# The tail of a small language model on eight cores: one more output half added by GpSimd, one left in PSUM, eight unread products around the down projection

## The chip, the cores and the metric

The kernel runs on the 8 cores of one Trainium2 chip (two dies of four cores). Each core computes one of the eight sequences (256 tokens) alone; the weights go to all cores and no core waits for another. The metric is the device time of the slowest core, in microseconds (us), the median of several runs.

## The reference, cut to what matters

```python
h = tok(x)                                    # four gathered rows of W and a bias per token, [8, 256, 1024]
h = h + attn(layernorm(h))                    # 4 layers of width 128, long convolution and MLP
h = h + ffn(layernorm(h))

def ffn(x):                                   # H = 1024, I = 512
    qg, sg = dynamic_quant(x, inv_gate);  qu, su = dynamic_quant(x, inv_up)
    inter = silu(quant_gemm(qg, sg, w_gate, s_wgate)) * quant_gemm(qu, su, w_up, s_wup)
    qi, si = dynamic_quant(clip(inter, -10, 10), inv_inter)
    return (qi @ w_down.T) * si * s_wdown[None, :]
```

The change lies in the last two lines: the down product, its two scales, and the sum with `h`.

## The kernel before, in words

Each core has its 256 tokens as two tiles (`t` = 0, 1) of 128 tokens, one token to a partition. Every engine has its own instruction list in program order, written out by hand; semaphores are the only tie between them, and an engine that waits holds up all that stands behind it on its list. After the tower, the feed-forward part runs for both tiles, interleaved. Its end, which is all that the change touches, goes like this:

- TensorE (PE) makes the gate and up products (`product`, L713), then for each tile `turn_inter` (L721: four transposes of the quantised intermediate, `ixs`), and `down` (L730: two halves of 512 output columns, four products each, into the PSUM banks `PAIR_DOWN[t] + h`). The last products before `turn_inter(0)` are those of tile 1.
- ScalarE (ACT) rounds tile 0's intermediate (`quantise_inter`, L433) and copies the transposes back out of PSUM in two pieces (`copy_inter`, L428, into `qi_t`). VectorE (DVE) rounds tile 1's (L1151).
- VectorE multiplies each half by the token's scale `qis` and the column scales `s_d` (`output_scaled`, L1155), from PSUM into `od`, an SBUF tile that the profile calls `part`, as it does `oo`.
- Each half then needs `h0` added, into `oo`. `POOL_HALVES = (2, 0)` says how many halves of each tile GpSimd (POOL) adds (`add_out`, L314); the rest is VectorE's (`output_added`, L1160): both halves of tile 1.
- The sync engine's queue (SPq, L245) stores the four halves in the order (0,0), (0,1), (1,0), (1,1), written here as (tile, half). Each store waits for its own add: `oo_done` where GpSimd adds, `o2_done` where VectorE does. It issues none out of order.

`keep_warm(n)` (L633) issues n products of 512 columns into bank 0 that nobody reads. Before the change it is called three times, all of them ahead of or among the gate and up products.

Of the kernel before, what the change touches and what calls it, by code (L numbers as in the profile page):

```python
# [9 lines left out]
ALU = mybir.AluOpType  # L10
# [22 lines left out]
def tower_kernel(nc, d, out):  # L33
# [28 lines left out]
    with ctx:  # L62
        def sb(name, shape, dt=F32):
            return ctx.enter_context(nc.sbuf_tensor(name, shape, dt))
# [4 lines left out]
        psum = ctx.enter_context(nc.psum_tensor("psum", [P, 8, HALF], F32))  # L69
# [47 lines left out]
        h0 = sb("h0", [P, TILES, V])  # L117
# [17 lines left out]
        od, oo = ([part[t][m] for t in TILE] for m in (2, 3))  # L135
        q_t = [[sb(f"q_t_{m}_{t}", [P, V], BF16) for t in TILE] for m in range(2)]
        amax, qs, qr = (sb(n, [P, TILES, 2]) for n in ("amax", "qs", "qr"))
        imax, qis, qir = (sb(n, [P, TILES, 1]) for n in ("imax", "qis", "qir"))
# [20 lines left out]
        PAIR_DOWN = (6, 2)  # L159
# [4 lines left out]
        def halves(bank):  # L164

            return psum[:, bank, 0:HALF // 2].bitcast(F16)

        def rounded_halves(x, k):

            return x.bitcast(F16).rearrange("p (n two) -> p n two", two=2)[:, k * P:(k + 1) * P, 0]  # L170

        def half(x, h):
            return x[:, h * HALF:(h + 1) * HALF]
# [18 lines left out]
        def s(name, t=None):  # L192
            return S[name] if t is None else S[name, t]
# [6 lines left out]
        def spread_rows(name, n):  # L200
            return d[name].rearrange("(a n) -> a n", a=1).to_broadcast([P, n])

        POOL_HALVES = (2, 0)
        LAG = 1

        FIRST_STEADY = 2
# [14 lines left out]
        def _(sp):  # L221
# [19 lines left out]
            for t in TILE:  # L241
                for h in range(2):
                    sp.wait_ge(s("oo_done", t), h + 1) if h < POOL_HALVES[t] \
                        else sp.wait_ge(s("o2_done", t), h - POOL_HALVES[t] + 1)
                    sp.dma_start(out[t * P:(t + 1) * P, h * HALF:(h + 1) * HALF], half(oo[t][:, :], h))\  # L245
# [6 lines left out]
        def _(pool):  # L252
# [58 lines left out]
            def add_out(t):  # L311
                for h in range(POOL_HALVES[t]):
                    pool.wait_ge(s("od_done", t), h + 1)
                    g.tensor_tensor(half(oo[t][:, :], h), half(od[t][:, :], h), half(h0[:, t, :], h), ALU.add)\  # L314
                        .then_inc(s("oo_done", t), 1)

            _, (t_last, l_last) = phases(LAST_SLOT)
            rstd(t_last, ln_mlp(l_last))
            rstd(0, LN_LAST)
# [8 lines left out]
        def _(act):  # L328
# [49 lines left out]
            for k, (bank, _, at, n) in enumerate(weight_groups):  # L378
                act.wait_ge(s("lnw_turned"), k + 1)
                last = a.copy(ln_w[:, at:at + n, :], psum[:, bank, 0:n * C].rearrange("p (n c) -> p n c", n=n))  # L380
                last.then_inc(s("lnw_copied"), 1)
# [49 lines left out]
            def quantise_inter(t):  # L431
                act.wait_ge(s("inter_step", t), 6)
                a.activation(ixs[:, t, :], ixs[:, t, :], ACT.Identity, bias=round_up, scale=qir[:, t, :])\  # L433
                    .then_inc(s("i_rounded", t), 1)

            _, m = phases(LAST_SLOT)
            last_input(0)
            mlp_input(*m)
# [29 lines left out]
        def _(pe):  # L468
# [237 lines left out]
            def product(t, m, h):  # L706

                if h == 0:

                    pe.wait_ge(s("h1_copied", t), m + 1)  # L710
                pe.wait_ge(s("copied", t), 2 * m + h + 1)
                for k in range(h * KV // 2, (h + 1) * KV // 2):
                    last = t_.matmul(psum[:, (BANK_UP if m else BANK_GATE)[t], :], q_t[m][t][:, k * P:(k + 1) * P],  # L713
                                     (wu if m else wg)[:, k, :], start=(k == 0), stop=(k == KV - 1))
                if h:
                    last.then_inc(s("up_done" if m else "gate_done", t), 1)

            def turn_inter(t):
                pe.wait_ge(s("i_rounded", t), 1)
                for k in range(KI):  # L720
                    last = t_.transpose(halves(BANK_INTER[t])[:, k * P:(k + 1) * P], rounded_halves(ixs[:, t, :], k),  # L721
                                        ident_half[:, :])
                last.then_inc(s("turned_i", t), 1)

            def down(t, h):

                for k in range(KI):
                    if h == 0 and k % 2 == 0:
                        pe.wait_ge(s("copied_i", t), k // 2 + 1)
                    last = t_.matmul(psum[:, PAIR_DOWN[t] + h, :], qi_t[:, t, k * P:(k + 1) * P],  # L730
                                     wd[:, k, h * HALF:(h + 1) * HALF], start=(k == 0), stop=(k == KI - 1))
                last.then_inc(s("down_done", t), 1)
# [35 lines left out]
            product(1, 1, 0)  # L768
            product(1, 1, 1)
            pe.wait_ge(s("loaded_wd"), 16)  # L770
            turn_inter(0)
            down(0, 0)
            down(0, 1)
            turn_inter(1)
            down(1, 0)
            down(1, 1)

# [2 lines left out]
        def _(dve):  # L780
            v = nc.vector
            tt, ts = v.tensor_tensor, v.tensor_scalar
# [369 lines left out]

            def output_scaled(t, h):
                dve.wait_ge(s("down_done", t), h + 1)
                v.scalar_tensor_tensor(half(od[t][:, :], h), psum[:, PAIR_DOWN[t] + h, :], qis[:, t, :],  # L1155
                                       half(s_d[:, :], h), ALU.mult, ALU.mult).then_inc(s("od_done", t), 1)

            def output_added(t, h):
                dve.wait_ge(s("od_done", t), h + 1)
                tt(half(oo[t][:, :], h), half(od[t][:, :], h), half(h0[:, t, :], h), ALU.add)\  # L1160
                    .then_inc(s("o2_done", t), 1)

            _, m = phases(LAST_SLOT)
# [50 lines left out]
            for t in TILE:  # L1214
                for h in range(2):
                    output_scaled(t, h)

            for h in range(2):
                output_added(1, h)


# [54 lines left out]
```

## Time and profile before

| | |
|---|---|
| median of 3 runs | 110.8 us (110.76 to 111.85) |
| the profiled execution | 110.71 us, span 108.6 us on its slowest core |
| spans of cores 0 to 7 | 108.6, 108.6, 108.4, 107.7, 107.9, 106.8, 108.6, 107.4 us |
| busy in the span (core 6) | PE 87.5 us (81%), DVE 83.8 us (77%), ACT 37.3 us (34%), POOL 31.4 us (29%) |
| last chain of work (core 6) | PE 41%, DVE 35%, ACT 10%, issue 4%, DMA 3%, POOL 3% |

The span runs from a core's first instruction to its last; 2.1 us of the profiled execution's time lie outside it. All times in this text are counted from the start of each core's own span. The busy shares are averages over stages that differ much, and say little of the last ten microseconds. In a timeline a row may merge several instructions: "x8" is eight of them, and the duration is that of all eight. The granted clock is 1.00 where TensorE runs at 2.4 GHz and 0.50 where it runs at 1.2 GHz.

### The profile page before, as it was taken

What the parts mean: (1) busy time and instruction counts of PE and PEld (TensorE: products, weight loads), DVE (VectorE), ACT (ScalarE), POOL (GpSimd) and SP (SyncE); (2) the same over time, 40 slices, a digit from 0 to 9 for tenths busy, and PEclk for the clock granted to TensorE, in tenths of its full rate; (3) what the DMA queues carried; (4) which work ended last, traced back from release to release, by engine and by line L of the source; (5) the groups of instructions that cost most, each with busy time, mean ns of one, the idle gap of its engine ahead of it and who ended that gap; (6) DMA issues with size and microseconds to landing.
All of it is one profiled execution on the core that took longest, in us unless ns stands there. A gap on an engine that the chain in (4) does not pass through costs nothing.

```text
span 108.6 us, 1517 instructions; the slowest of 8 cores (106.8 to 108.6 us)
## 1 busy us (share of the span) xinstructions
PE 87.5 (81%) x496; PEld 58.8 (54%) x496; DVE 83.8 (77%) x295; ACT 37.3 (34%) x79; POOL 31.4 (29%) x51
## 2 busy tenths in 40 slices
PE   0099999989798988898989898999887859838730
PEld 0037845745595767786868686867534325313300
DVE  5789996989987568657867696725899997999490
ACT  1455400501400304031312223112845999652300
POOL 4670633221024238423241514212206000000800
PEclk9999999999999999999999999999999999997699
DMA  3479999868999997899999900000000000000045
GB/s 33 125 187 256 311 313 278 288 174 201 223 104 261 350 318 235 139 151 184 175 166 175 166 12 0 6 0 0 0 0 0 0 0 0 0 0 9 12 181 193
DMA packets 5770, 14.20 MB, mean 131 GB/s; under 512 B 1537, under 2 KB 1793, under 8 KB 5378
## 3 DMA queue, kind: packets, MB, share of 16 engines
q0 software_dynamic: 1584, 7.34, 31.0%
q1 hardware_dynamic: 3888, 6.72, 22.1%
q10 hardware_dynamic: 290, 0.04, 0.5%
q8 instruction: 4, 0.07, 0.2%
q14 instruction: 4, 0.03, 0.1%
HBM read 16.17 MB, written 1.05 MB: 158 GB/s over the span
## 4 chain that ended last, share of the span: by engine, by line
PE 41%; DVE 35%; ACT 10%; issue 4%; DMA 3%; POOL 3%; ACTq 1%; DVEq 1%
PE psum L535 6%; PE psum L489 5%; PE psum L730 5%; PE psum L553 4%; PE psum L642 4%; PE psum L694 4%; DVE ur L950 4%; PE psum L482 3%; DVE st_row L903 3%; DMA tok_row<-in_rows 3%; DVE mv L908 3%; POOL rs L265 3%; DVE ui L953 2%; DVE amax L1098 2%; DVE rdiag L919 2%
## 5 line engine op out<-in xcount | busy, mean ns | idle before, releaser
L265 POOL TENSOR_TENSOR rs<-mv,half_exp 128x1 f32<-128x1 f32 x22 | 13.2, 609 | 36.9 <-DVE mv L908 36.9
L535 PE MATMUL psum<-rdiag,n 128*128 128x128 f32 x36 | 8.5, 323 | 3.5 <-DVE rdiag L919 3.2
L589 PE MATMUL psum<-w,hid 128*128 128x128 f32 x64 | 10.2, 287 | 0.0
L256 POOL DMA_INDIRECT part<-in_tok_table,tok_rows x8 | 7.8, 974 | 7.8 <-DMA part<-in_tok_table,tok_rows 5.2
L489 PE MATMUL psum<-part,ident 128*128 128x512 f32 x20 | 9.5, 614 | 0.0
L343 ACT COPY z<-psum 128x128 f32<-128x128 f32 x8 | 2.1, 265 | 21.0 <-PE psum L535 21.0
L576 PE MATMUL psum<-z,w 128*128 128x128 f32 x64 | 9.0, 284 | 0.4 <-ACT z L343 0.4
L535 PEld LDWEIGHTS psum<-rdiag,n 128*128 128x128 f32 x36 | 5.3, 188 | 7.4 <-DVE rdiag L919 7.4
L589 PEld LDWEIGHTS psum<-w,hid 128*128 128x128 f32 x64 | 8.2, 191 | 1.4 <-ACT hid L348 1.4
L576 PEld LDWEIGHTS psum<-z,w 128*128 128x128 f32 x64 | 7.8, 191 | 1.2 <-ACT z L343 0.5
L903 DVE BATCH_NORM_STATS2 st_row<-psum 128x6 f32<-128x128 f32 x16 | 4.7, 296 | 4.7 <-PE psum L589 2.6
L482 PE MATMUL psum<-tok_row,ones_row 1*128 1x512 f32 x4 | 3.7, 1085 | 5.3 <-DMA tok_row<-in_rows 5.3
L348 ACT ACTIVATE hid<-psum 128x256 f32<-128x256 f32 x16 | 6.1, 384 | 5.2 <-PE psum L576 4.7
L314 POOL TENSOR_TENSOR part<-part,h 128x512 f32<-128x512 f32 x2 | 2.5, 1268 | 17.1 <-DVE part L1155 17.1
L269 POOL TENSOR_TENSOR sy<-y,rot 128x128 f32<-128x128 f32 x8 | 4.4, 547 | 9.6 <-ACT y L339 8.3
L943 DVE TENSOR_TENSOR cy<-y,rot 128x128 f32<-128x128 f32 x8 | 2.3, 292 | 5.7 <-ACT y L339 5.7
L489 PEld LDWEIGHTS psum<-part,ident 128*128 128x128 f32 x20 | 3.9, 205 | 3.8 <-issue 3.6
L730 PE MATMUL psum<-wd,qi_t 128*128 128x512 bf16 x16 | 4.9, 461 | 1.1 <-ACT qi_t L428 1.1
L339 ACT ACTIVATE y<-psum 128x128 f32<-128x128 f32 x8 | 2.2, 277 | 9.9 <-PE psum L535 9.9
L919 DVE TENSOR_SCALAR rdiag<-ident,rs 128x128 f32<-128x128 f32 x18 | 5.0, 283 | 0.7 <-POOL rs L265 0.7
L530 PE MATMUL psum<-cols,ident 128*128 128x128 f32 x32 | 5.5, 288 | 0.0
L412 ACT ACTIVATE part<-part,small,qr 128x1024 f32<-128x1024 f32 x4 | 5.0, 1242 | 1.4 <-DVE qr L1108 1.4
(161 smaller groups left out, 196.9 us busy)
## 6 DMA issues: line engine op xcount, KB each, us to landing
w<-in_w SPq DMA_DIRECT2D x8, 256.0 KB, 5.6
wg<-in_wg POOLq DMA_DIRECT2D x1, 1024.0 KB, 9.8
wu<-in_wu POOLq DMA_DIRECT2D x1, 1024.0 KB, 16.5
wd<-in_wd POOLq DMA_DIRECT2D x1, 1024.0 KB, 21.3
out<-part SPq DMA_DIRECT2D x4, 256.0 KB, 2.1
win<-in_win SPq DMA_DIRECT2D x1, 512.0 KB
wout<-in_wout SPq DMA_DIRECT2D x1, 512.0 KB, 12.6
inv_g<-in_inv_gate SPq DMA_DIRECT2D x1, 512.0 KB, 11.3
```

Of the source, the lines that this page charges most:

```text
L256: g.indirect_dma_start(part[t][k][:, :], None, d["tok_table"].rearrange("k r v -> (k r) v"), bass.IndirectOffsetOnAxis(ap=tok_rows[:, t * ...
L265: g.tensor_tensor(rs[:, t, :], mv[:, t, 1:2], half_exp[:, 0:1], ALU.pow).then_inc(s("ln_rstd", t), 1)
L348: a.activation(hid[:, t, h * 2 * P:(h + 1) * 2 * P], psum[:, BANK_W1 + h, 0:2 * P], ACT.Silu).then_inc(s("hid_done", t), 1)
L482: t_.matmul(psum[:, PAIR_FIRST[t] + h, :], ones_row[:, :], half(tok_row[:, :], h), start=True, stop=False, skip_group_check=True)
L489: last = t_.matmul(psum[:, PAIR_FIRST[t] + h, :], ident[:, :], half(part[t][k][:, :], h), start=start, stop=stop, skip_group_check=True)
L530: t_.matmul(psum[:, bank, 0:P], ident[:, :], bias.to_broadcast([P, P]), start=True, stop=False, skip_group_check=True)
L535: return t_.matmul(psum[:, bank, 0:P], src[:, t, :], rdiag[:, t, :], start=False, stop=True, skip_group_check=True)
L576: last = t_.matmul(psum[:, BANK_W1 + k // 2, k % 2 * P:(k % 2 + 1) * P], w1[:, l, k * P:(k + 1) * P], z[:, t, :], start=False, stop=True, ...
L589: last = t_.matmul(residual(t), hid[:, t, k * P:(k + 1) * P], w2[:, l, k, :], start=False, stop=(l == LAYERS - 1 and k == KF - 1), skip_gr ...
L730: last = t_.matmul(psum[:, PAIR_DOWN[t] + h, :], qi_t[:, t, k * P:(k + 1) * P], wd[:, k, h * HALF:(h + 1) * HALF], start=(k == 0), stop=(k ...
L903: v.bn_stats(st_row[:, t, 0:2, :], src).then_inc(s("ln_stats", t), 1)
L919: ts(rdiag[:, t, :], ident[:, :], rs[:, t, :], None, ALU.mult).then_inc(s(done, t), 1)
```

## The change

Three edits, all at the end of the program:

1. `POOL_HALVES` becomes `(2, 1)`: GpSimd adds (1,0) too, after its two of tile 0, and the store of (1,0) waits for GpSimd.
2. VectorE's scaled (1,1) is written back into the PSUM bank it was read from, and the add of (1,1) reads it there.
3. Eight more products that nobody reads: four ahead of `turn_inter(0)`, two ahead of each tile's `down`.

```diff
-        POOL_HALVES = (2, 0)
+        POOL_HALVES = (2, 1)
@@ TensorE
             pe.wait_ge(s("loaded_wd"), 16)
+            keep_warm(4)
             turn_inter(0)
+            keep_warm(2)
             down(0, 0)
             down(0, 1)
             turn_inter(1)
+            keep_warm(2)
             down(1, 0)
             down(1, 1)
@@ VectorE
             def output_scaled(t, h):
                 dve.wait_ge(s("down_done", t), h + 1)
-                v.scalar_tensor_tensor(half(od[t][:, :], h), psum[:, PAIR_DOWN[t] + h, :], qis[:, t, :],
+                down_sum = psum[:, PAIR_DOWN[t] + h, :]
+
+                v.scalar_tensor_tensor(half(od[t][:, :], h) if h < POOL_HALVES[t] else down_sum, down_sum, qis[:, t, :],
                                        half(s_d[:, :], h), ALU.mult, ALU.mult).then_inc(s("od_done", t), 1)
             def output_added(t, h):
                 dve.wait_ge(s("od_done", t), h + 1)
-                tt(half(oo[t][:, :], h), half(od[t][:, :], h), half(h0[:, t, :], h), ALU.add)\
+                tt(half(oo[t][:, :], h), psum[:, PAIR_DOWN[t] + h, :], half(h0[:, t, :], h), ALU.add)\
                     .then_inc(s("o2_done", t), 1)
@@
-            for h in range(2):
-                output_added(1, h)
+            output_added(1, 1)
```

On TensorE's list, the end of the program; `wg` stands for the unread products, `ixs` for the transposes, `wd` for the down products:

```order
 L713 MATMUL psum<-wg,q_t_1 128x512 x4
 L713 MATMUL psum<-wu,q_t_1 128x512 x8
+L633 MATMUL psum<-wg 128x512 x4
 L721 MATMUL psum<-ident_half,ixs 128x128 x4
+L633 MATMUL psum<-wg 128x512 x2
 L730 MATMUL psum<-wd,qi_t 128x512 x8
 L721 MATMUL psum<-ident_half,ixs 128x128 x4
+L633 MATMUL psum<-wg 128x512 x2
 L730 MATMUL psum<-wd,qi_t 128x512 x8
```

Eight products came in, and nothing else moved on this engine.

On VectorE's list before, its last instructions (`part_2` is `od`, `part_3` is `oo`):

```order
280 L1151 TENSOR_SCALAR ixs<-ixs,qir,small 128x512
281 L1155 SCALAR_TENSOR_TENSOR part_2<-psum,qis,s_d 128x512 x4
282 L1160 TENSOR_TENSOR part_3<-part_2,h 128x512 x2
283 L62 UNCONDITIONAL_BRANCH
```

The same place after the change:

```order
280 L1154 TENSOR_SCALAR ixs<-ixs,qir,small 128x512
281 L1160 SCALAR_TENSOR_TENSOR part_2<-psum,qis,s_d 128x512 x3
282 L1160 SCALAR_TENSOR_TENSOR psum<-psum,qis,s_d 128x512
283 L1165 TENSOR_TENSOR part_3<-psum,h 128x512
284 L62 UNCONDITIONAL_BRANCH
```

One add left VectorE, and the other one reads PSUM; it stands directly behind the instruction that makes its input. GpSimd's last row is the add of L314, x2 before and x3 after; the store queue's list is the same.

## Rows read from the trace of the kernel before

**Rows 1.** The view of all cores: span in us, mean granted TensorE clock.

```profile
core 0: 108.6 us, clock 0.993
core 1: 108.6 us, clock 0.982
...
core 5: 106.8 us, clock 1.000
core 6: 108.6 us, clock 0.984
```

**Rows 2.** Timeline of TensorE, core 0: start, duration, instruction [idle before it, releaser].

```profile
97.72 0.38 PE L721 MATMUL psum<-ident_half,ixs 128*128 128x128 f16 x4 [1.48 <-ACT ixs L433]
98.67 1.90 PE L730 MATMUL psum<-wd,qi_t 128*128 128x512 bf16 x8 [0.57 <-ACT qi_t L428]
100.77 0.40 PE L721 MATMUL psum<-ident_half,ixs 128*128 128x128 f16 x4 [0.20 <-DVE ixs L1151]
101.73 1.90 PE L730 MATMUL psum<-wd,qi_t 128*128 128x512 bf16 x8 [0.57 <-ACT qi_t L428]
```

**Rows 3.** Timeline of TensorE, core 6, the same stretch.

```profile
98.19 2.71 PE L730 MATMUL psum<-wd,qi_t 128*128 128x512 bf16 x8 [0.57 <-ACT qi_t L428]
100.69 0.63 PE L721 MATMUL psum<-ident_half,ixs 128*128 128x128 f16 x4
101.89 2.20 PE L730 MATMUL psum<-wd,qi_t 128*128 128x512 bf16 x8 [0.57 <-ACT qi_t L428]
```

**Rows 4.** Timeline of TensorE, core 1, the down products of both tiles.

```profile
97.61 3.39 PE L730 MATMUL psum<-wd,qi_t 128*128 128x512 bf16 x8 [0.57 <-ACT qi_t L428]
...
101.98 1.90 PE L730 MATMUL psum<-wd,qi_t 128*128 128x512 bf16 x8 [0.57 <-ACT qi_t L428]
```

**Rows 5.** Timeline of TensorE, core 5, the down products of tile 0.

```profile
97.24 1.90 PE L730 MATMUL psum<-wd,qi_t 128*128 128x512 bf16 x8 [0.57 <-ACT qi_t L428]
```

**Rows 6.** Windows, core 1: stretch, length, PE busy, granted clock, DMA share, GB/s.

```profile
98.00:100.00 2.00, 2.00 (x7) 0.50 0.00 0
```

**Rows 7.** Timeline of VectorE, core 0.

```profile
102.81 1.61 DVE L1155 SCALAR_TENSOR_TENSOR part<-psum,qis,s_d 128x512 f32<-128x512 f32 x2 [0.78 <-PE psum L730]
104.34 1.28 DVE L1160 TENSOR_TENSOR part<-part,h 128x512 f32<-128x512 f32 x2
```

**Rows 8.** Timeline of GpSimd, core 0.

```profile
101.45 2.49 POOL L314 TENSOR_TENSOR part<-part,h 128x512 f32<-128x512 f32 x2 [17.07 <-DVE part L1155]
```

**Rows 9.** Timeline of the store queue, core 0, the issues of (1,0) and (1,1).

```profile
105.05 0.33 SPq L245 DMA_DIRECT2D out<-part  x1
...
105.65 0.33 SPq L245 DMA_DIRECT2D out<-part  x1
```

**Rows 10.** Windows, core 0, the last stores: stretch, length, granted clock, DMA share, GB/s.

```profile
105.92:107.27 1.35, 0.94 1.00 373
107.27:108.60 1.33, 0.50 0.02 5
```

**Rows 11.** Groups by line, core 6: out<-in shapes xcount, then busy us, mean ns, idle before.

```profile
L887 DVE TENSOR_TENSOR h<-part,psum 128x512 f32<-128x512 f32 x4 | 2.7, 686 | 1.1 <-PE psum L489 1.0
...
L1160 DVE TENSOR_TENSOR part<-part,h 128x512 f32<-128x512 f32 x2 | 1.3, 683 | 0.0
```

**Rows 12.** The chain that ended last, core 0: start, duration, what.

```profile
81.55 1.51 PE psum L633 x7
```

**Rows 13.** Timeline of core 6, VectorE and GpSimd side by side in the tower.

```profile
46.65 0.29 DVE L943 TENSOR_TENSOR cy<-y,rot 128x128 f32<-128x128 f32 x1 [0.89 <-ACT y L339]
46.69 0.56 POOL L269 TENSOR_TENSOR sy<-y,rot 128x128 f32<-128x128 f32 x1 [1.25 <-ACT y L339]
```

**Rows 14.** Timeline of core 6: GpSimd's adds, VectorE's scaled halves and adds of tile 1.

```profile
100.98 2.49 POOL L314 TENSOR_TENSOR part<-part,h 128x512 f32<-128x512 f32 x2 [17.08 <-DVE part L1155]
...
103.27 1.61 DVE L1155 SCALAR_TENSOR_TENSOR part<-psum,qis,s_d 128x512 f32<-128x512 f32 x2 [1.58 <-PE psum L730]
104.80 1.28 DVE L1160 TENSOR_TENSOR part<-part,h 128x512 f32<-128x512 f32 x2
```

## The prediction

> **What bounds the kernel now.** I read the view of all cores first, since the metric is the slowest of them. In the profiled execution three cores share the longest span, 108.6 us, and the shortest is 106.8 [rows 1]. The reader is to see that the three did not get there alike. Core 0 has a mean clock of 0.993, cores 1 and 6 have 0.982 and 0.984, and the page's clock row of core 6 dips only in its last slices. So I went to the timeline of TensorE at the end of the program, core by core.
>
> On core 0 tile 0's eight down products take 1.90 us, and from their start to the start of tile 1's it is 101.73 - 98.67 = 3.06 us [rows 2]. Core 5 [rows 5], core 3 and core 7 show the same two numbers within 0.02. On core 1 the same eight products take 3.39 us, and the distance is 101.98 - 97.61 = 4.37 us [rows 4], with a granted clock of 0.50 from 98 to 100 us [rows 6]. Core 6 is between: 2.71 us, 101.89 - 98.19 = 3.70, and its second eight take 2.20 [rows 3]. Cores 2 and 4 lie between 6 and 1. So on four of eight cores the clock fell from 2.4 to 1.2 GHz about where the down products begin; ahead of that TensorE had waited 1.48 us before four short transposes and 0.57 us behind them [rows 2]. The fall costs 4.37 - 3.06 = 1.31 us at most (core 1) and (3.70 - 3.06) + (2.20 - 1.90) = 0.94 at least (core 6).
>
> Then the tail. On core 0 VectorE's two scaled halves of tile 1 run from 102.81 to 104.42 and its two adds from 104.34 to 105.62 [rows 7]; the first add ends 0.68 after its start [rows 11], at 105.02, and the store of (1,0) is issued at 105.05, that of (1,1) at 105.65 [rows 9]. From 105.92 to 107.27 the DMA engines are busy without a break, at a share of 1.00 and 373 GB/s, and moving both halves takes just that 1.35 us [rows 10]. The reader is to see that the end is bound by the store traffic: it begins 0.87 us behind the issue of **(1,0)** and lasts 1.35 us, and the second issue, 0.60 later, is early enough for a transfer that can only begin 0.68 behind the first. The time at which (1,0) is issued is the term; that of (1,1) has some 0.08 us to spare.
>
> **The change, part by part.** *(a) One add less on VectorE, (1,0) on GpSimd.* GpSimd's two adds of tile 0 run from 101.45 for 2.49 us [rows 8], each 1.27, starting 1.22 apart. A third one is queued behind them: it starts at 103.9 and ends at 101.45 + 2.49 + 1.22 = 105.16. Its input, scaled (1,0), is ready at 102.81 + 0.75 = 103.56, so it waits for GpSimd, not for data. VectorE had that sum at 105.02. On a core at full clock **(1,0) is issued 0.14 us later**, at 105.19, and the two transfers with it. The whole 0.14 counts, because the stores are in order and the DMA engines have nothing of tile 1 to move before. On a core whose clock fell, GpSimd is done with tile 0 at 103.47, the input comes at 104.02, and the third add would end at 105.29, against VectorE's 105.48 [rows 14]: 0.19 earlier. If the clock no longer falls, all cores are of the first kind: +0.14.
>
> *(b) VectorE's add of (1,1).* It moves from third to second place behind scaled (1,1): start 104.42 plus a few hundredths, since it must wait for its own input, end at about 105.15 instead of 105.62. The issue of (1,1) follows that of (1,0), which occupies the queue 0.33 us [rows 9]: 105.52 at the earliest. The transfer begins behind that of (1,0) in any case. So this edit, worth 0.5 us on VectorE, is worth nothing in the sum; it has 0.37 us of slack on VectorE, which also covers what is not known of it. An add with one PSUM input takes 686 ns against 683 without [rows 11]: nothing. VectorE writes PSUM nowhere in this trace; bounded by the nearest row, 0.75 for a write to SBUF, and by the slack above, I take 0.75, as from the same engine at the same width, and either end leaves the sum as it is.
>
> *(c) The unread products.* Seven such products run in 1.51 us, 0.216 each [rows 12]. Four ahead of `turn_inter(0)` take 0.86 us of an idle 1.48; two behind the transposes take 0.43 of an idle 0.57 [rows 2]. Both waits are for ScalarE, which does not get slower, so at full clock they cost nothing; the semaphore that ScalarE waits for is raised by the last transpose, ahead of them on the list. Their cover would be gone only if the clock were at 1.2 GHz, where a product takes 3.39 / 8 = 0.42 [rows 4]: two take 0.85, that is 0.28 us too long. What they may bring is the clock. At 2.4 GHz core 1 would save 1.31 us and core 6 0.94. The distance can't shrink below 3.06, since behind that tile 1's transposes wait for VectorE's rounding (0.20 us idle ahead of them, for L1151 [rows 2]): the next in line. No row shows the clock with products at this place, so the bounds are 0 (it falls all the same) and the full 0.94 to 1.31. I take the full value: four cores kept their clock with the same program, so little is wanting on the others, and 1.3 of the 2.05 us of waiting around tile 0's transposes is filled. The Trainium skill, in "TensorE: Matmul & The Clock Gate", part 1, says that "the default state is throttled, and activity releases the throttle", and in part 4 that a transpose doesn't count as busy in the same way. By these the products around the transposes count where the transposes don't, and the clock holds, which gives the full value; if idle and transposing were alike to the clock, the lower bound, 0, would be as near.
>
> *The sum against the profiled execution.* 110.71 us, 2.11 of them outside the span; the median of the runs is 110.8, so the execution is a typical one. Core 0 kept its clock: 108.6 + 0.14 = 108.75. Core 1: 108.6 - 1.31 + 0.14 = 107.4. Core 6: 108.6 - 0.94 + 0.14 = 107.8. From the start of the down products to the end of the span a full-clock core takes 108.6 - 98.67 = 9.93 us (core 0) to 106.8 - 97.24 = 9.56 (core 5) [rows 1, 2, 5]; by these core 6 would end at 107.9 to 108.3, so 107.8 is the low end for it. Taken literally, core 0 decides and the result is 108.75 + 2.11 = 110.9: **nothing gained, 0.15 lost**. But core 0 is the latest at the start of the down products by chance or by habit, which one execution can't tell: the starts run from 97.24 (core 5) to 98.67, 1.4 us apart, and the difference arises long before. With the clock held, the time is that of the latest start, plus the length, 0.14 and 2.11. In other executions I take the latest start between core 6's 98.19 [rows 3] and core 0's 98.67, at 98.4, and a length between the two, nearer to the late core's, 9.85: 98.4 + 9.85 + 0.14 + 2.11 = 110.5. **I predict 110.5 us.** The bulk of a gain of one microsecond on half the cores is lost to the maximum over eight.
>
> **The rivals.** *1, the whole gain.* Late starts belong to no core, and the slowest core of an ordinary execution is one whose clock fell: the time is then that of core 6, 107.8 + 2.11 = 109.9. For it: two of the three slowest had lost the clock. Against it: core 0.
>
> *2, slower than before: GpSimd's third add.* It is queued behind two others and gates the first of the last two stores. It decides as soon as the slowest core is one that held its clock before, as core 0 did: 110.9. For it: GpSimd ends (1,0) after VectorE's old time on every full-clock core, always by the same 0.14. Against it: only that the other half of the cores gain more.
>
> *3, the clock still falls.* Then two products at 0.42 stand in a gap of 0.57, +0.28, and GpSimd gives back 0.19: core 6 at 108.7, 110.8; with a late start, 98.4, and a loss of 1.31 it is 98.4 + 9.93 + 1.31 + 0.1 + 2.11 = 111.8. I take 111.1.
>
> *4, GpSimd and VectorE block each other.* The third add reads and writes SBUF while VectorE scales and adds (1,1). If one instruction had to wait for the other, the third add would start at 104.42 instead of 103.94 and the add of (1,1) behind it at 105.7: (1,0) 0.5 later, the last transfer 0.7 later, 111.4. Against it: a multiply on VectorE (0.29 us) and one on GpSimd (0.56 us), each with two SBUF inputs, ran at 46.65 and 46.69 side by side [rows 13], and GpSimd's second add ran beside scaled (1,0) [rows 7, 8] at its usual length. The Trainium skill's "SBUF — State Buffer", section on the two sides of SBUF, has an exclusive lock between a GpSimd instruction and a VectorE one with two SBUF inputs; rows 13 don't show it. By the page, too, the add from PSUM is free of it, since it has one SBUF input; so it gives this rival little.
>
> **How the numbers follow.** Forecast, clock held and a start at about 98.4 (110.5, its own range 110.1 to 110.8): 0.45. Rival 1 (109.9): 0.2. Rival 2 (110.9): 0.2. Rival 3 (111.1): 0.1. Rival 4 (111.4): 0.05. The range 109.8 to 111.2 takes in the first three and most of the fourth. A measurement of this kernel tells about 1% from no change, 1.1 us: faster than 109.7 is the better half of rival 1 and an early set of starts, 0.17; slower than 111.9 is the end of rivals 3 and 4, 0.05; within it, 0.78.
>
> **What would show it in the profile after.** The eight down products of tile 0 at 1.90 us and 3.06 us between the tiles on all eight cores, clock 1.00 there: (c) right. GpSimd with three adds end to end, the store of (1,0) issued some 3.7 us behind its first: (a) right. An add from PSUM that ends 0.4 before its store is issued, and DMA at a share of 1.00 for 1.35 us up to the end: (b) hidden. The slowest core is the one with the latest start of the down products. The prediction is wrong if a late start is rarer than I think (lower), if a clock still reads 0.50 between 98 and 101 us, or if an instruction on VectorE or GpSimd grows while both run (higher).

## The result and the profile after

The changed kernel takes **110.25 us** (median of 18 runs, 109.67 to 111.54), the kernel before, beside it, 110.67 (18 runs, 110.33 to 111.94). The ratio is **0.9957, 95% interval 0.9941 to 0.9974**: faster by 0.4%, against the 0.3% that 110.5 stood for. Executions in a slower state that any kernel can fall into, one of these 18, count in the medians but neither in the ratios nor in the means and counts below.

All cores of the profiled execution (110.93 us), to hold against [rows 1]:

```profile
core 0: 107.1 us, clock 0.991
core 1: 108.8 us, clock 0.997
...
core 3: 107.7 us, clock 1.000
...
core 6: 107.4 us, clock 0.999
```

TensorE on its slowest core, 1, to hold against [rows 2 to 4]: start, duration, instruction, idle before.

```profile
96.46 1.03 PE L633 MATMUL psum<-wg 128*128 128x512 bf16 x4
98.01 0.40 PE L721 MATMUL psum<-ident_half,ixs 128*128 128x128 f16 x4 [0.53 <-ACT ixs L433]
98.25 0.59 PE L633 MATMUL psum<-wg 128*128 128x512 bf16 x2
98.98 1.90 PE L730 MATMUL psum<-wd,qi_t 128*128 128x512 bf16 x8
101.16 0.40 PE L721 MATMUL psum<-ident_half,ixs 128*128 128x128 f16 x4 [0.28 <-DVE ixs L1154]
101.39 0.59 PE L633 MATMUL psum<-wg 128*128 128x512 bf16 x2
102.12 1.90 PE L730 MATMUL psum<-wd,qi_t 128*128 128x512 bf16 x8
```

The unread products stand in what were waits, and both tiles' down products take 1.90 us, as on all seven other cores. The windows of core 1 (stretch, length, PE busy, clock, DMA share, GB/s) have the clock at 1.00 where core 1 had 0.50 before [rows 6]:

```profile
97.00:99.00 2.00, 1.33 (x10) 1.00 0.01 4
99.00:101.00 2.00, 1.88 (x8) 1.00 0.00 0
```

The timeline of VectorE, GpSimd and the store queue on core 1, to hold against [rows 7 to 9] (GpSimd's row merges three adds, the queue's last row two issues):

```profile
101.85 3.71 POOL L314 TENSOR_TENSOR part<-part,h 128x512 f32<-128x512 f32 x3 [17.07 <-DVE part L1160]
...
103.20 0.75 DVE L1160 SCALAR_TENSOR_TENSOR part<-psum,qis,s_d 128x512 f32<-128x512 f32 x1 [0.78 <-PE psum L730]
104.06 0.76 DVE L1160 SCALAR_TENSOR_TENSOR psum<-psum,qis,s_d 128x512 f32<-128x512 f32 x1
104.85 0.69 DVE L1165 TENSOR_TENSOR part<-psum,h 128x512 f32<-128x512 f32 x1
...
105.59 0.81 SPq L245 DMA_DIRECT2D out<-part  x2
```

GpSimd ends (1,0) at 101.85 + 3.71 = 105.56, it is issued at 105.59, 5.04 us behind the start of VectorE's rounding of tile 1 (L1154, at 100.55). Before, on core 0, the rounding started here and (1,0) was issued at 105.05 [rows 9], 4.89 behind:

```profile
100.16 0.55 DVE L1151 TENSOR_SCALAR ixs<-ixs,qir,small 128x512 f32<-128x512 f32 x1
```

The issue is 0.15 us later, where 0.14 was forecast, although VectorE ends (1,1) already at 105.54. The last transfers then run without a break, over the same 1.35 us, 0.87 behind the issue, as in [rows 10] (stretch, length, clock, DMA share, GB/s):

```profile
106.45:107.80 1.35, 1.00 0.99 370
```

Behind them the span of this core goes on for 1.0 us, and that of core 0 before for 1.33 [rows 10], so two single cores can't be compared over 0.15 us.

The chain that ended last now goes through GpSimd, not VectorE's adds:

```profile
100.55 0.55 DVE ixs L1154
101.10 0.67 DVE part L1160
101.85 2.49 POOL part L314 x2
104.34 1.22 POOLq L62
```

### The profile page after: what moved, and what is told of

Same layout as the page of the kernel before. It is cut to its first block, busy times and chain, and to the rows that moved or that the text cites. A ratio compares the mean times of both kernels' runs of the same rounds, so it can differ in the third digit from the quotient of the medians.

```text
span 108.8 us, 1532 instructions; the slowest of 8 cores (107.1 to 108.8 us)
## 1 busy us (share of the span) xinstructions
PE 89.8 (83%) x504; PEld 59.6 (55%) x504; DVE 83.5 (77%) x294; ACT 37.2 (34%) x79; POOL 32.6 (30%) x52
## 4 chain that ended last, share of the span: by engine, by line
DVE 39%; PE 29%; DMA 10%; ACT 8%; POOL 5%; issue 4%; POOLq 1%; DVEq 0%
DMA part<-in_tok_table,tok_rows 8%; PE psum L489 7%; PE psum L535 6%; PE psum L553 4%; PE psum L694 4%; DVE ur L953 4%; DVE st_row L906 3%; DVE mv L911 3%; POOL rs L265 3%; DVE ui L956 2%; DVE rdiag L922 2%; POOL part L314 2%; DVE amax L1101 2%; ACT xb L401 2%; DVE cy L946 2%
## 5 line engine op out<-in xcount | busy, mean ns | idle before, releaser
L489 PE MATMUL psum<-part,ident 128*128 128x512 f32 x20 | 11.0, 697 | 0.9 <-DMA part<-in_tok_table,tok_rows 0.9
L314 POOL TENSOR_TENSOR part<-part,h 128x512 f32<-128x512 f32 x3 | 3.7, 1269 | 17.1 <-DVE part L1160 17.1
L417 ACT ACTIVATE q_t<-psum,small 128x512 bf16<-128x512 f16 x8 | 5.0, 680 | 1.2 <-PE psum L701 1.1
```

Of the source, the lines that this page charges most:

```text
L489: last = t_.matmul(psum[:, PAIR_FIRST[t] + h, :], ident[:, :], half(part[t][k][:, :], h), start=start, stop=stop, skip_group_check=True)
```

## The experiments

Every run lists the span and the clock of all cores, so each kernel has some 11 executions of 8 cores. I use three numbers beside the ratio: the **mean span** over all cores and executions (its uncertainty, one standard error, is about 0.05 us, 0.08 for e7; the ratio's interval is some 0.3 us to either side), the mean span of the slowest core, and the number of core records with a mean clock of 0.985 or less, which in the profiles are exactly the cores whose clock fell under the down products. Values from 0.986 to 0.999 belong there to a fall behind TensorE's last product, as in the second of [rows 10], which delays nothing. e1 to e4, e5 to e8 and e9 to e12 ran on three chips, each group beside its own runs of the kernel before.

| kernel | ratio (95%) | mean span, before's | slowest core, before's | clock 0.985 or less |
|---|---|---|---|---|
| e1 products only | 0.9926 (0.9900 to 0.9952) | 107.42, 108.03 | 108.10, 108.81 | 2 of 96 |
| e2 adds only | 1.0015 (0.9989 to 1.0041) | 108.00, 108.03 | 108.80, 108.81 | 45 of 88 |
| e3 add from SBUF | 0.9989 (0.9959 to 1.0020) | 107.60, 108.03 | 108.44, 108.81 | 0 of 88 |
| e4 swapped adds | 0.9918 (0.9892 to 0.9944) | 107.23, 108.03 | 107.87, 108.81 | 0 of 88 |
| e5 four only | 0.9944 (0.9914 to 0.9973) | 107.36, 107.90 | 108.06, 108.74 | 0 of 88 |
| e6 two and two only | 0.9933 (0.9907 to 0.9959) | 107.38, 107.90 | 107.98, 108.74 | 0 of 88 |
| e7 swapped, no products | 0.9964 (0.9930 to 0.9999) | 107.74, 107.90 | 108.41, 108.74 | 44 of 88 |
| e8 swapped, from SBUF | 0.9960 (0.9929 to 0.9992) | 107.66, 107.90 | 108.35, 108.74 | 1 of 88 |
| e9 changed, again | 0.9976 (0.9953 to 0.9999) | 107.56, 107.95 | 108.22, 108.67 | 4 of 96 |
| e10 products, again | 0.9972 (0.9942 to 1.0001) | 107.47, 107.95 | 108.24, 108.67 | 0 of 80 |
| e11 from SBUF, again | 0.9976 (0.9953 to 0.9999) | 107.56, 107.95 | 108.29, 108.67 | 2 of 88 |
| e12 swapped adds, again | 0.9943 (0.9915 to 0.9971) | 107.30, 107.95 | 107.98, 108.67 | 0 of 96 |

In the kernel before, the last column is 154 of 280, 127 of 248 and 147 of 272.

**e1: the products alone.**

```diff
+            keep_warm(4)
             turn_inter(0)
+            keep_warm(2)
...
             turn_inter(1)
+            keep_warm(2)
```

> Term (c) alone: the eight unread products, with both adds of tile 1 on VectorE as before. Theory: the clock reads 1.00 under all down products, on all cores, and the store of (1,0) is issued 4.89 us behind the start of VectorE's rounding of tile 1, as on the full-clock cores before, not 5.03 as in the changed kernel; so a ratio to before of 0.9945 (110.05 us), a little better than the changed kernel's 0.9957. Rival (the gain came from the adds): ratio 1.000. Rival (GpSimd's third add costs nothing because the store traffic has slack): 0.9957.

Mean span -0.61 us, and the clock held. The ratio, 0.9926, is a little better than the 0.9945 expected, and in the second comparison (e10) it is 0.9972. In its profile, core 4, the store of (1,0) is issued 105.32 - 100.44 = 4.88 behind VectorE's rounding:

```profile
100.44 0.55 DVE L1154 TENSOR_SCALAR ixs<-ixs,qir,small 128x512 f32<-128x512 f32 x1
...
105.32 0.33 SPq L245 DMA_DIRECT2D out<-part  x1
```

The gain is the products'.

**e2: the adds alone.** The change without the three `keep_warm` lines.

> Terms (a) and (b) alone: GpSimd adds (1,0), the add of (1,1) reads PSUM, no new unread products. Theory: the clock still falls to 0.50 on about half of the cores at tile 0's down products (8 products in 2.7 to 3.4 us). A core whose clock fell issues (1,0) 0.19 us earlier than before, one at full clock 0.14 later: ratio 0.998 to 1.001. Rival (the gain came from the adds): 0.996.

Nothing gained: mean span -0.03. Half the cores still lose the clock; core 3 of its profile:

```profile
97.72 2.60 PE L730 MATMUL psum<-wd,qi_t 128*128 128x512 bf16 x8 [0.57 <-ACT qi_t L428]
...
101.32 2.32 PE L730 MATMUL psum<-wd,qi_t 128*128 128x512 bf16 x8 [0.57 <-ACT qi_t L428]
```

An average of 0.14 later on one half and 0.19 earlier on the other is -0.03, but the uncertainty of the difference, 0.07, is too large to tell it from nothing.

**e3: (1,1) through SBUF.**

```diff
-                v.scalar_tensor_tensor(half(od[t][:, :], h) if h < POOL_HALVES[t] else down_sum, down_sum, qis[:, t, :],
+                v.scalar_tensor_tensor(half(od[t][:, :], h), down_sum, qis[:, t, :],
...
-                tt(half(oo[t][:, :], h), psum[:, PAIR_DOWN[t] + h, :], half(h0[:, t, :], h), ALU.add)\
+                tt(half(oo[t][:, :], h), half(od[t][:, :], h), half(h0[:, t, :], h), ALU.add)\
```

> The changed kernel, but scaled (1,1) stays in SBUF and VectorE's add of (1,1) has two SBUF inputs, beside GpSimd's third add. Theory: nothing changes, since (1,1) has 0.4 us of slack and the two engines run side by side: third add 1.25 us, VectorE's add 0.69, ratio 0.9957. Rival (one blocks the other): VectorE's add ends only behind GpSimd's, 1.3 us or more from its start, and the second of the last stores is issued over 0.5 us later: ratio 0.999 or more if that reaches the last transfer.

The theory fell on one point. GpSimd and VectorE, core 1, GpSimd's third add and VectorE's only one:

```profile
102.60 1.26 POOL L314 TENSOR_TENSOR part<-part,h 128x512 f32<-128x512 f32 x1
103.15 1.25 DVE L1165 TENSOR_TENSOR part<-part,h 128x512 f32<-128x512 f32 x1
```

GpSimd's add ends at 103.86; VectorE's, 0.69 us long in the changed kernel, takes 1.25 and ends at 104.40, 0.54 behind. GpSimd's add keeps its 1.26, so VectorE alone is held back while GpSimd runs. Whether it stands still or only crawls, the rows don't tell. The ratio, 0.9989, hinted that this reaches the end, but could not say so; e11 below decides.

**e4: the adds dealt out another way.**

```diff
-        POOL_HALVES = (2, 1)
+        POOL_HALVES = (1, 1)
...
             for t in TILE:
                 for h in range(2):
                     output_scaled(t, h)
-
-            output_added(1, 1)
+                output_added(t, 1)
```

> The changed kernel with the adds dealt out another way: GpSimd adds (0,0) and (1,0), VectorE adds (0,1), from PSUM, in its 0.78 us of waiting between the tiles, and (1,1). Theory (the issue of (1,0) sets the end): GpSimd is free when scaled (1,0) comes, its add ends 1.27 us behind it, (1,0) is issued 0.33 us earlier than in the changed kernel, and the two last transfers end 0.33 earlier: ratio 0.9927. Rival (the end is set by VectorE's last add or by a length that does not depend on (1,0)): 0.9957.

The ratio is 0.9918 where 0.9927 was expected, the mean span 0.80 under before. GpSimd and VectorE, core 0:

```profile
100.62 1.27 POOL L314 TENSOR_TENSOR part<-part,h 128x512 f32<-128x512 f32 x1 [17.08 <-DVE part L1160]
102.80 1.26 POOL L314 TENSOR_TENSOR part<-part,h 128x512 f32<-128x512 f32 x1 [0.92 <-DVE part L1160]
```

```profile
101.23 0.69 DVE L1165 TENSOR_TENSOR part<-psum,h 128x512 f32<-128x512 f32 x1
101.97 0.75 DVE L1160 SCALAR_TENSOR_TENSOR part<-psum,qis,s_d 128x512 f32<-128x512 f32 x1
```

VectorE's add of (0,1) fits into its wait, and GpSimd's second add waits 0.92 us for data: it is no longer a queue that holds (1,0) back. VectorE's rounding of tile 1 and the issue of (1,0) on the same core:

```profile
99.33 0.55 DVE L1154 TENSOR_SCALAR ixs<-ixs,qir,small 128x512 f32<-128x512 f32 x1
...
104.09 0.33 SPq L245 DMA_DIRECT2D out<-part  x1
```

That is 4.76 us, against 5.04 in the changed kernel: 0.28 earlier, where 0.33 was expected.

**e5 and e6: which products.** The kernel before plus only the four ahead of tile 0's transposes, and plus only the two ahead of each tile's down products (the lines of e1's diff).

> Before, plus only the four unread products ahead of tile 0's transposes. They fill 0.86 us of the wait of 1.48, nothing of the wait of 0.57. If activity anywhere in that stretch is what holds the clock, 1.00 under all down products and the same result as all eight (ratio 0.993, mean span of all cores 0.6 us under before's). If the products behind the transposes are needed too, some cores still fall: ratio 0.996 to 1.000.

> Before, plus only the two unread products behind each tile's transposes. They fill 0.43 us of waiting, half of what the four do, so if the amount counts more cores fall here than with the four: ratio 0.995 to 1.000, mean span 0.1 to 0.5 under before's. If what counts is that the last products ahead of the down products stand near them, it is 0.993.

Either is enough: -0.54 and -0.52 in mean span, no core with the clock of a fallen one. TensorE in e6, core 2, with the 1.48 us of waiting still whole:

```profile
97.10 0.38 PE L721 MATMUL psum<-ident_half,ixs 128*128 128x128 f16 x4 [1.48 <-ACT ixs L433]
97.32 0.59 PE L633 MATMUL psum<-wg 128*128 128x512 bf16 x2
98.05 1.90 PE L730 MATMUL psum<-wd,qi_t 128*128 128x512 bf16 x8
```

Of e6's two branches it is the second that came: it holds the clock with half of the filling of e5, so the amount did not decide here.

**e7: the swap without products.** e4 without the three `keep_warm` lines.

> The adds dealt out as in the swapped version (GpSimd (0,0) and (1,0), VectorE (0,1) and (1,1)), without the eight products. If the two effects simply add, mean span 107.9 against 108.0 before (on a core whose clock fell the input of (1,0) is late and GpSimd is free in both, so only full-clock cores gain 0.2) and a ratio of 0.998; the clock still falls on half of the cores. If the swap alone were the gain, 0.992.

Mean span -0.16, with an uncertainty of 0.09, where 0.1 was expected, and the clock fallen on half the cores. Within that uncertainty swap and products add up: 0.16 and 0.5 to 0.6 against 0.80 and, in e12, 0.65 for both.

**e8: the swap from SBUF.** e4 with e3's diff.

> The swapped version, but both scaled halves that VectorE adds stay in SBUF. GpSimd's add of (0,0) starts 0.6 us ahead of VectorE's add of (0,1). If a VectorE instruction with two SBUF inputs is held until GpSimd's is done, as the profile of the version with the add from SBUF suggests (1.26 us instead of 0.69), VectorE's add of (0,1) takes 1.2 us, scaled (1,0) starts 0.4 to 0.5 us later and so do the last stores: ratio 0.996 against 0.992, mean span 0.4 over the swapped version's 107.23. If both only share, no difference.

-0.24 against before, where e4 has -0.80 and, in e12, -0.65. Here the held add costs something, since VectorE's next instruction, scaled (1,0), is on the path. The size is better read in the trace. VectorE and then GpSimd, core 7:

```profile
99.97 0.55 DVE L1154 TENSOR_SCALAR ixs<-ixs,qir,small 128x512 f32<-128x512 f32 x1
...
101.87 1.21 DVE L1165 TENSOR_TENSOR part<-part,h 128x512 f32<-128x512 f32 x1
103.01 1.40 DVE L1160 SCALAR_TENSOR_TENSOR part<-psum,qis,s_d 128x512 f32<-128x512 f32 x2
```

```profile
101.26 1.27 POOL L314 TENSOR_TENSOR part<-part,h 128x512 f32<-128x512 f32 x1 [17.07 <-DVE part L1160]
...
103.83 1.26 POOL L314 TENSOR_TENSOR part<-part,h 128x512 f32<-128x512 f32 x1 [1.29 <-DVE part L1160]
```

GpSimd ends at 102.53, VectorE's add 0.55 later, at 103.08. Scaled (1,0) then starts 103.01 - 99.97 = 3.04 us behind the rounding, against 101.97 - 99.33 = 2.64 in e4, and GpSimd's add of (1,0) 3.86 behind it, against 3.47: the held add costs **0.4 us** here, as the 0.4 to 0.5 of the expectation had it. (The distance of e8 and e4 in mean span, 0.56, is one between two chips; by e12 it is 0.41.) The scaled halves, with one input from PSUM, do not stretch beside GpSimd.

**e9 to e12: four of them side by side.** The changed kernel and those of e1, e3 and e4, on one chip. (The last label says otherwise, but its kernel is e4's, with all eight products.)

> The changed kernel itself, on the same chip and beside the same runs of the kernel before as the next three, because the chips differ by about 0.1 us. Theory: mean span of all cores 0.50 under that of before (0.61 for the products, less 0.14 for GpSimd's third add on every core), ratio 0.995.

> The products alone, again. Theory: 0.61 under before in mean span, and 0.14 under the changed kernel. Rival (GpSimd's third add costs nothing): equal to the changed kernel within 0.05.

> The changed kernel with the add of (1,1) from SBUF, again. VectorE's add is held behind GpSimd's, its store is issued 0.55 us behind that of (1,0), and a transfer takes 0.68: theory equal to the changed kernel within 0.05. Rival (the held add reaches the end): 0.1 or more above it, as the first comparison hinted.

> The swapped adds with all eight products, again: mean span 0.27 to 0.33 under the changed kernel and 0.8 under before, ratio 0.992.

The changed kernel is 0.39 under before, where 0.50 was expected, the products alone 0.48 (0.61 expected), the swapped version 0.65 (0.8 expected); each is less than in the first comparison, the order the same. From e9 to e10 it is 0.09, with an uncertainty of 0.08: in line with 0.14, but not clear of 0. From e9 to e11 it is 0.00 with an uncertainty of 0.07, so no effect of the held add of (1,1) on the end is seen, and the hint of e3 was chance. From e9 to e12 it is 0.26 with an uncertainty of 0.06, just under the expected 0.27 to 0.33.

**The same terms in the kept profiles.** Most of the spread of the spans is that of the starts, and it drops out when only the time from the start of VectorE's rounding of tile 1 to the end of the core's span is taken, on the cores whose clock held. The means over the twelve profiled executions that can be compared (not those of e5 and e7), with an uncertainty of about 0.03 us each (0.04 for e8):

| kernels | cores | rounding of tile 1 to the end |
|---|---|---|
| two adds on GpSimd, both of tile 0: before, e1, e6, e10 | 28 | 8.28 us |
| three adds: changed, e2, e9 | 20 | 8.44 us |
| three adds, (1,1) from SBUF: e3, e11 | 16 | 8.38 us |
| swapped adds: e4, e12 | 16 | 8.12 us |
| swapped, from SBUF: e8 | 8 | 8.48 us |

So the third add costs 0.16 us in the span, 0.13 with e3 and e11 counted in, and with an uncertainty of 0.05 at most (0.14 forecast). The held add of (1,1) costs nothing that can be seen, the swap brings 0.32 against the changed kernel (0.33 expected), and the held add of e8 costs 0.36.

**The best version** is e4: 109.94 and 110.02 us in its two sets of runs, against 110.89 and 110.69 before.

## Why the prediction was right, and where a step was not

*What bounds the end* held: (1,0)'s issue, then 0.87 and 1.35 us. The issue of (1,0) came 0.28 us earlier in e4, and the end 0.32 (0.26 in mean span). In e3 and e11 that of (1,1) came later, 0.55 us behind (1,0)'s and not 0.37, and the end did not move.

*(a)* held: the issue is 0.15 us later against 0.14, and the end of the span 0.13 to 0.16 by the kept profiles (0.09 with an uncertainty of 0.08 by the mean spans). On top of it comes a cost that the sum did not have. The time outside the slowest core's span is 2.17 or 2.18 us in the five sets of runs in which GpSimd has three adds (the changed kernel, e2, e3, e9, e11), and 2.06 to 2.09 in all others, before included: 0.1 us. It depends neither on the products (e2) nor on what VectorE reads (e3), nor on how late GpSimd ends: in e8 that is 105.09 - 99.97 = 5.12 us behind the rounding, in the changed kernel 105.56 - 100.55 = 5.01, and e8 has 2.06. Its cause is open.

*(b)* was right in the sum, nothing, and e11 shows it. Its slack was a little mis-sized: two issues in a row stand 0.37 us apart (105.59 and 105.96, core 1) and not 0.33, so of the transfer's 0.68 there are 0.31 left and not 0.35. The write to PSUM took 0.76 us, the 0.75 that was assumed. The queue's four issues on core 1, with the shortest, the median and the longest in ns, of which the longest is the last:

```profile
L245 SPq DMA_DIRECT2D out<-part x4: 333/346/429, 103.1 to 106.0; - x4
```

*(c)* held: the clock stays. Forecast was 0.94 to 1.31 us on about half of the cores, which is 0.5 to 0.65 in the mean; e1, e5, e6 and e10 measured 0.61, 0.54, 0.52 and 0.48. The Trainium skill's "TensorE: Matmul & The Clock Gate", part 4, on transposes was brought in as a reason for products near them; e5 and e6 hold the clock alike with products before and behind, so the runs neither need it nor refute it.

*The maximum over eight cores* is the step that was mis-sized. "Nothing gained, 0.15 lost" would have been the result if core 0 were late by habit. It is not: in the 17 executions of the changed kernel that were compared, the slowest core was core 0 to 7 in 2, 3, 5, 1, 1, 1, 1 and 3 of them. But the prediction also ends with "the bulk of a gain of one microsecond on half the cores is lost to the maximum over eight", and gave the products 110.8 - 110.5 + 0.14 = 0.44 us on the slowest core. Measured are 0.71, 0.68, 0.76 and 0.43 (e1, e5, e6, e10), 0.64 in the mean, no less than the 0.54 of the mean core. The reason is in the 100 compared executions of the kernel before: in 75 of them the slowest core is one with a mean clock of 0.985 or less, in 20 it is not, in 5 both kinds share the longest span. The profiled execution of before, in which core 0 was as long as cores 1 and 6, was such a case.

In the terms of the sum (98.4 + 9.85 + 0.14 + 2.11) the measured 110.25 comes out as follows. The slowest core of the five profiled executions with three adds (changed, e2, e3, e9, e11) takes 9.81 to 10.05 us from the start of its down products to its end, 9.90 in the mean, where 9.85 + 0.14 stood. The mean slowest span of 108.09 less 9.90 puts the latest start at 98.2, and 98.2 + 9.90 + 2.17 = 110.27. The 98.2 is worked back and not read: the latest starts that can be read, in the twelve profiled executions that can be compared, lie between 98.07 and 99.29, and their median is just the 98.4 that was assumed. How the remaining 0.3 us divides between start and length is thus not settled. That the number came within 0.25 us is in part luck: the products brought 0.2 more than the sum gave them, and the third add cost 0.1 more outside the span.

*Rival 4* was argued away on a wrong reading. The step said that GpSimd and VectorE, each with two SBUF inputs, "ran at 46.65 and 46.69 side by side" and that "rows 13 don't show" an exclusive lock. In rows 13 VectorE was first by 0.04 us, and nobody can see there what GpSimd's 0.56 us contain. Where GpSimd is first (e3, e8) VectorE's add ends only 0.54 to 0.55 us behind it. The rule of the Trainium skill, "SBUF — State Buffer", section on the two sides of SBUF, was right in that the one that starts second is held back, with 1.25 us against 0.69 as its number here. In the changed kernel nothing is held, since the add of edit (b) has one SBUF input. But the rival's 111.4 would not have come without that edit either: it is VectorE that is held, not the third add, and e11 has the time of e9.

*Rival 1* (109.9) had the mechanism, in 75 of 100 executions, and too short a span: it took core 6's 107.8, where the slowest core has 108.09 in the mean, and the cost outside the span came on top; *rival 2* is true of its mechanism and too small to turn the sign; *rival 3* did not occur.

## What to carry to other kernels

Before adding work to an engine off the path, place it against the one instant that it gates: here GpSimd's third add was queued behind two others and gave (1,0) later than the engine that it relieved, while the same add, with another one handed back, was worth 0.3 us. On a metric that is the maximum over cores, sort the cores by the cause of their delay, and over many executions: in a single one the slowest core was as long as one that the loss had not struck, but over 100 the fallen clock was on the slowest core in three of four, and taking it away was worth 0.64 us there against 0.54 in the mean. To see whether GpSimd holds VectorE back, look for a row in which GpSimd starts first, and if it does, put one operand of VectorE's instruction in PSUM.

## What the hardware did that I had not expected

- In the kernel before, 428 of 800 core records have a mean clock of 0.985 or less, with waits of only 1.48 and 0.57 us around four transposes, and two products of 0.22 us behind each tile's transposes were enough to hold it, as were four ahead of tile 0's (e6, e5).
- TensorE starts the transposes sooner after ScalarE when four products run in the wait: in the changed kernel, core 1, ScalarE's rounding (rows below) ends at 97.96 and TensorE starts at 98.01, 0.05 us behind; before, on core 6, it was 97.09 (96.29 + 0.80) and 97.24, 0.15 us. Since tile 1's chain runs through VectorE, this 0.10 us changes nothing at the end: the distance of the two tiles' down products grew from 3.06 to 3.14 (3.14 with only the four products of e5, 3.07 with only those of e6).
- A VectorE add with two SBUF inputs that starts behind a GpSimd add ends 0.54 to 0.55 us after it, where it would have run beside it for 0.66 to 0.71 us (e3, e8). With one input from PSUM it takes its usual 0.69 us beside GpSimd.

ScalarE's rounding of tile 0 in the changed kernel, core 1, and before, core 6:

```profile
97.16 0.80 ACT L433 ACTIVATE ixs<-ixs,small,qir 128x512 f32<-128x512 f32 x1
...
96.29 0.80 ACT L433 ACTIVATE ixs<-ixs,small,qir 128x512 f32<-128x512 f32 x1
...
97.24 0.38 PE L721 MATMUL psum<-ident_half,ixs 128*128 128x128 f16 x4 [1.48 <-ACT ixs L433]
```
